# Cross-attention over channels: order of the first weight load, a third bank for the scores, and two operations of VectorE moved

### What is the reference?

```python
q = conv1(x, to_q_w, to_q_b)
k = conv1(source, to_k_w, to_k_b)
k = jnp.einsum('bdm,mk->bdk', k, proj_k)          # v the same
scores = jnp.einsum('bdhn,bdhk->bhnk', qh, kh) / DH ** 0.5    # 16 heads, DH 8, N 512, K 128
prob = jax.nn.softmax(scores, axis=-1)
msg = conv1(jnp.einsum('bhnk,bdhk->bdhn', prob, vh).reshape(b, D, N), merge_w, merge_b)
h = conv1(jnp.concatenate([x, msg], axis=1), mlp_w1, mlp_b1)
h = relu(bn_gamma * (h - bn_mean) * rsqrt(bn_var + BN_EPS) + bn_beta)
x = x + conv1(h, mlp_w2, mlp_b2)
...
# the feed-forward part that follows needs, for each of its three weights (1792 x 512):
d = w - base
coeff = jnp.mean(jnp.abs(d))
W = base + coeff * jnp.sign(d)
```

### What does the change do?

The first load of `SW` and `SB` is issued after the packing of the second queries and the last loads of x, instead of before both. The scores of batches 1 to 7 use three PSUM banks (bank A, which also takes the queries and the turned maxima, joins 0 and 1 from the fifth score on), and wait for the maximum three before; a table places two of them in steps 9 and 13, so that the last is issued at step 17 instead of 19. `dve_fold` keeps its two reads of PSUM in the middle of slot 0; its four dependent operations go behind the sums at the slot's end. The LayerNorm into `XN` moves from the sixteenth maximum of a slot to the eighth.

```diff
--- before.py
+++ after.py
@@ -208,7 +208,8 @@
 
     sem, ps, fe, ffn = s.sem, s.ps, s.front, s.ffn
     Q, KB, VE = s.Q, s.KB, s.VE
-    HL, J, LAG, DEPTH = 4, 16, 4, 12
+    HL, J, DEPTH = 4, 16, 12
+    SCORES_IN = {4: (0,), 5: (1,), 6: (2,), 7: (3,), 8: (4,), 9: (5, 6), 10: (7,), 11: (8,), 12: (9,), 13: (10, 11), 14: (12,), 15: (13,), 16: (14,), 17: (15,)}
     SCALE = 8 ** -0.5
     PV, A, X = (4, 5), 6, 7
     x_in = [sem(f"x_in{b}") for b in range(NB)]
@@ -244,6 +245,10 @@
 
         return 2 + b if not symbolic(b) and b < 2 else A
 
+    def scores_bank(b, j):
+
+        return (A, 0, 1)[(j - 4) % 3] if j >= 4 and has_before(b, 1) else j % 2
+
     def sums_bank(b):
 
         return 3 if has_after(b, 1) else PV[1]
@@ -332,9 +337,13 @@
         if q == 0:
             pe.wait_ge(q_packed[g], (b + 1) * 48)
             pe.wait_ge(kb_ready, 4 * b + g + 1)
-        if j >= 2:
+        if j >= 4 and has_before(b, 1):
+            pe.wait_ge(s_taken, b * J + j - 2)
+            if j == 4:
+                pe.wait_ge(qlo_done, min(b + 2, NB))
+        elif j >= 2:
             pe.wait_ge(s_taken, b * J + j - 1)
-        nc.tensor.matmul(ps[:, j % 2, :], Q[0:96, p, g, q * P:(q + 1) * P], KB[0:96, p, g, :], start=True, stop=True).then_inc(s_ready, 1)
+        nc.tensor.matmul(ps[:, scores_bank(b, j), :], Q[0:96, p, g, q * P:(q + 1) * P], KB[0:96, p, g, :], start=True, stop=True).then_inc(s_ready, 1)
 
     def pe_max_turn(pe, b):
         pe.wait_ge(max_split, b + 1)
@@ -512,7 +521,7 @@
         dve.wait_ge(s_ready, b * J + j + 1)
         if j == 0:
             dve.wait_ge(max_split, b)
-        nc.vector.tensor_reduce(s.mx[:, q, g, 0:HL], ps[:, j % 2, :].rearrange("p (h k) -> p h k", h=HL), AX.X, ALU.max).then_inc(s_taken, 1)
+        nc.vector.tensor_reduce(s.mx[:, q, g, 0:HL], ps[:, scores_bank(b, j), :].rearrange("p (h k) -> p h k", h=HL), AX.X, ALU.max).then_inc(s_taken, 1)
         if j == J - 1:
             dve.wait_ge(s_taken, (b + 1) * J)
             dve.wait_ge(max_turned, b)
@@ -551,17 +560,20 @@
         nc.vector.scalar_tensor_tensor(s.X[:, b, :], ps[:, tail_bank(b, 2), :], s.cols0[:, 7:8], s.X[:, b, :], ALU.add, ALU.add).then_inc(res_done, 1)
 
     def dve_fold(dve):
-
-        link = linked(dve, bn_chain)
+        dve.wait_ge(fold_ready, 1)
+        nc.vector.tensor_tensor(s.bn[:, 4:6], s.cols0[:, 16:18], ps[:, X, 256:258], ALU.add).then_inc(bn_chain, 1)
+        nc.vector.tensor_copy(s.weff[:, :], ps[:, X, 0:256]).then_inc(fold_taken, 1)
+
+    def dve_fold_rest(dve):
         c = s.cols0
-        dve.wait_ge(fold_ready, 1)
         dve.wait_ge(bn_rstd, 1)
-        link(nc.vector.tensor_tensor(s.bn[:, 4:6], c[:, 16:18], ps[:, X, 256:258], ALU.add))
-        nc.vector.tensor_copy(s.weff[:, :], ps[:, X, 0:256]).then_inc(fold_taken, 1)
-        link(nc.vector.tensor_tensor(s.bn[:, 2:4], s.bn[:, 0:2], c[:, 8:10], ALU.mult))
-        link(nc.vector.tensor_tensor(s.bn[:, 6:8], s.bn[:, 4:6], c[:, 12:14], ALU.subtract))
-        link(nc.vector.tensor_tensor(s.bn[:, 8:10], s.bn[:, 6:8], s.bn[:, 2:4], ALU.mult))
-        link(nc.vector.tensor_tensor(s.bn[:, 10:12], s.bn[:, 8:10], c[:, 10:12], ALU.add))
+        nc.vector.tensor_tensor(s.bn[:, 2:4], s.bn[:, 0:2], c[:, 8:10], ALU.mult).then_inc(bn_chain, 1)
+        dve.wait_ge(bn_chain, 2)
+        nc.vector.tensor_tensor(s.bn[:, 6:8], s.bn[:, 4:6], c[:, 12:14], ALU.subtract).then_inc(bn_chain, 1)
+        dve.wait_ge(bn_chain, 3)
+        nc.vector.tensor_tensor(s.bn[:, 8:10], s.bn[:, 6:8], s.bn[:, 2:4], ALU.mult).then_inc(bn_chain, 1)
+        dve.wait_ge(bn_chain, 4)
+        nc.vector.tensor_tensor(s.bn[:, 10:12], s.bn[:, 8:10], c[:, 10:12], ALU.add).then_inc(bn_chain, 1)
 
     def pool_keys(pool, b, p):
         if b < 2:
@@ -601,10 +613,10 @@
             load_x(sp, 2)
             for to, of in late_loads:
                 sp.dma_start(to, of).then_inc(late_in, 16)
-            side.sp(sp, 0, 0)
             pack(sp, 1, range(4))
             for b in range(3, NB):
                 load_x(sp, b)
+            side.sp(sp, 0, 0)
             pack_keys(sp)
             sp.wait_ge(k_packed, 192)
             sp.wait_ge(v_done, 4)
@@ -702,11 +714,12 @@
 
             def slot(b, p):
                 tail, ahead, next_scores = has_before(b, 1), has_after(b, 2), has_after(b, 1)
-                for j in range(J + LAG):
+                for j in range(J + 2):
                     if j < J:
                         pe_turned(pe, b, p, j)
-                    if j >= LAG and next_scores:
-                        pe_scores(pe, b + 1, 1 - p, j - LAG)
+                    if next_scores:
+                        for n in SCORES_IN.get(j, ()):
+                            pe_scores(pe, b + 1, 1 - p, n)
                     if not has_after(b, 1):
                         if j in (6, 8, 10, 12, 14):
                             ffn.pe_turn(pe, j // 2 - 3)
@@ -887,7 +900,9 @@
                             dve_fold(dve)
                     if j == J - 1:
                         dve_sums(dve, b)
-                    if j == J - 1 and has_after(b, 3):
+                        if not has_before(b, 1):
+                            dve_fold_rest(dve)
+                    if j == 7 and has_after(b, 3):
                         nc.vector.tensor_scalar(s.XN[:, b + 3, :], s.X[:, b + 3, :], s.mv[:, b + 3, 0:1], s.rstd[:, b + 3, :], ALU.subtract, ALU.mult).then_inc(xn_made, 1)
             for b in range(NB):
                 slot(b, b % 2)
```

### What did one profiled run look like?

One profiled execution on the slowest core, in us unless ns is written; L12 is line 12 of the kernel. 1 busy time (PEld: TensorE's weight loads), 2 busy tenths in 40 slices (PEclk: granted clock), 3 DMA queues, 4 the chain that ended last, 5 costly groups with the idle time before them and its releaser, 6 DMA issues. The chain is left out here.

```text
span 874.3 us, 11382 instructions
## 1 busy us (share of the span) xinstructions
PE 803.7 (92%) x3830; PEld 538.3 (62%) x3830; DVE 592.6 (68%) x1049; ACT 347.9 (40%) x594; POOL 237.3 (27%) x301
## 2 busy tenths in 40 slices
PE   7779799999799999998999999998888999999987
PEld 6534444444488877886887446867654666565545
DVE  4775777776668888896556713776466766776563
ACT  2556577778342222223332334321333434334310
POOL 3355355550222222212120011114021322231221
PEclk9988999999999999999999999999999999999999
DMA  8775455512131222215220920003411101110000
GB/s 224 251 222 174 165 181 181 180 37 97 49 104 51 95 94 96 96 56 186 96 96 25 405 106 1 1 1 93 123 53 38 30 20 48 50 37 13 13 13 24
DMA packets 34165, 83.55 MB, mean 96 GB/s; under 512 B 7298, under 2 KB 13188, under 8 KB 31012
## 3 DMA queue, kind: packets, MB, share of 16 engines
q1 hardware_dynamic: 31216, 79.28, 27.5%
q10 hardware_dynamic: 2900, 3.66, 1.4%
HBM read 65.47 MB, written 2.10 MB: 77 GB/s over the span
## 5 line engine op out<-in xcount | busy, mean ns | idle before, releaser
L936 POOL TENSOR_TENSOR RW<-RW,RB 128x1024 f32<-128x1024 f32 (+1 forms) x28 | 54.2, 1939 | 179.4 <-DMA RB<-in_base 170.3
L515 DVE TENSOR_REDUCE mx<-ps 128x4 f32<-128x512 f32 x128 | 83.1, 686 | 26.8 <-PE ps L337 26.5
L454 ACT ACTIVATE PT<-ps 128x512 f32<-128x512 f32 x128 | 73.5, 598 | 44.3 <-PE ps L360 43.5
L990 ACT ACTIVATE WH<-RB 128x1024 fp32r<-128x1024 f32 (+1 forms) x28 | 23.7, 847 | 143.4 <-DVE RB L1004 110.2
L360 PE MATMUL ps<-Q,KB 128*128 128x512 f32 x128 | 70.4, 555 | 8.9 <-DVE rrep L534 7.8
L1035 PE MATMUL ps<-XH,WH 128*128 128x512 f32 x208 | 65.1, 394 | 0.6 <-DVE WLO L1010 0.4
L337 PE MATMUL ps<-KB,Q 96*128 96x512 f32 x128 | 53.5, 433 | 12.3 <-DVE mx L515 8.1
L1035 PE MATMUL ps<-XLO,WH 128*128 128x512 f32 x208 | 64.1, 389 | 0.0
L1035 PE MATMUL ps<-XH,WLO 128*128 128x512 f32 x208 | 64.1, 389 | 0.0
L2112 POOL TENSOR_TENSOR be_var<-be_mv,eps 128x1 f32<-128x1 f32 x40 | 7.8, 195 | 207.2 <-DVE be_mv L1997 207.1
L1010 DVE TENSOR_TENSOR WLO<-RB,WH 128x1024 fp32r<-128x1024 f32 (+1 forms) x28 | 32.2, 1149 | 41.4 <-ACT WH L990 41.4
(11 more groups left out here) (341 smaller groups left out, 1809.6 us busy)
## 6 DMA issues: line engine op xcount, KB each, us to landing
SW<-in_w SPq DMA_DIRECT2D x7, 1536.0 KB, 6.6
SB<-in_base SPq DMA_DIRECT2D x7, 1536.0 KB, 10.4
Q<-QH SPq DMA_DIRECT2D x120, 64.0 KB, 2.0
RW<-in_w SPq DMA_DIRECT2D x14, 512.0 KB, 3.7
RB<-in_base SPq DMA_DIRECT2D x14, 512.0 KB, 4.5
Q<-QL SPq DMA_DIRECT2D x60, 64.0 KB, 2.0
RW<-in_w SPq DMA_DIRECT2D x14, 256.0 KB, 2.9
RB<-in_base SPq DMA_DIRECT2D x14, 256.0 KB, 3.3
```

Of the source, the lines that this page charges most:

```text
L454: nc.scalar.activation(s.PT[:, j % DEPTH, :], ps[:, 2 + j % 2, :], ACT.Exp, scale=SCALE).then_inc(exp_done, 1)
L515: nc.vector.tensor_reduce(s.mx[:, q, g, 0:HL], ps[:, j % 2, :].rearrange("p (h k) -> p h k", h=HL), AX.X, ALU.max).then_inc(s_taken, 1)
L936: self.nc.gpsimd.tensor_tensor(part(s.RW, first, p), part(s.RW, first, p), part(s.RB, first, p), ALU.subtract).then_inc(self.diff_done, 1)
```

### How fast was the old version?

| what | value |
|---|---|
| time, median of 3 | 874.43 us (873.42 to 876.59) |
| profiled execution | 877.14 us, its span 874.3 us |
| mean granted TensorE clock | 0.977 |
| busy over the span | TensorE 92%, VectorE 68%, ScalarE 40%, GpSimd 27% |
| 40 to 60 us | TensorE busy 7.98 and 6.14 of 10 us each, clock 1.00 and 0.89 |
| 60 to 80 us | TensorE busy 18.22 us, clock 0.71 |
| 80 to 100 us | TensorE busy 13.38 us, clock 0.91 |
| 120 to 140 us | TensorE busy 19.05, VectorE 14.71, ScalarE 15.91 us, clock 1.00 |
| 300 to 320 us (feed-forward) | TensorE busy 19.88 us, clock 1.00 |

### Did it help?

The kernel now needs 1.1% less time.

| | before | after |
|---|---|---|
| time, median of 8 each | 875.67 us (873.42 to 877.36) | 864.93 us (860.36 to 872.26) |
| ratio to before | | 0.9885, 95% interval 0.985 to 0.9919 |
| profiled execution, its span | 877.14 us, 874.3 us | 862.51 us, 860.4 us |
| mean granted clock in it | 0.977 | 0.984 |
| VectorE and TensorE busy, 80 to 100 us | 15.87 and 13.38 us | 16.44 and 18.52 us |

The change is faster by 1.15% by the ratio, and by 10.7 us by the medians. The time was forecast as 858 us; the measured 864.93 us lies inside the range of 852 to 866, near its slow end.

The account below looks back on a forecast made before the run. In-order TensorE was taken to bound the attention. Slot 0 5.5, half clock 1.5, slot 2 7.2 and boundaries 2.4 us sum to 16.6 us saved, so 858 us, range 852 to 866.

Parts of the forecast that it names:

- Slot 2: Start of slot 2: LayerNorm no longer meets GpSimd's subtraction, so 5.7 us go, plus about 1.5 us of half clock; 7.2 us.
- Slot 0: Slot 0: x ahead of 3 MB of weights and the batch-norm chain off the maxima, less what comes back; net 5 to 6 us.
- x arrive sooner: Slot 0: VectorE idled 4.14 us for the last x; with x ahead of weights its maxima begin about 4 us earlier.
- the batch-norm chain leave the maxima: Slot 0: the chain that ended at 58.26 us and held the scores 3.30 us leaves the maxima.
- a meeting of the moved LayerNorm with the subtraction: Slot 0, eighth maximum near 46 us: GpSimd still subtracts, so the moved LayerNorm waits 2 to 3 us.
- the chain at its new place: End of slot 0: the batch-norm chain, about 1.5 us, now stands ahead of the inverses that slot 1 needs.
- run 1 us sooner: Slot 0: GpSimd's subtraction, 43.18 to 49.94 us before the change, was to come perhaps 1 us earlier after it.
- Half clock: TensorE's half-clock stretch, 59 to 71 us, cost about 3 us more; 1 to 2 us counted as regained, 1.5 in the sum.
- Boundaries: Later slot boundaries: earlier scores remove the 1.55 us wait before the turned maxima; counted 0.4 us in six slots, 2.4 us.
- The load order: Slot 0: loading the last x ahead of 3 MB of weights lets its maxima begin about 4 us earlier.

### Why was the prediction right on the time and wrong on slot 0?

**Main cause.** The kernel got faster, 875.67 to 864.93 us, because one VectorE instruction, the LayerNorm of a later x (the `tensor_scalar` into `XN`), no longer starts while GpSimd runs its 6.7 us subtraction at the end of slot 1. It took 6.57 us there and held the reciprocals of the softmax sums behind it, and TensorE idled 5.67 us; moved to the eighth maximum it takes 0.54 us, and the slot behind is 7.07 us shorter. That move alone in the kernel before gives 0.9923 of the time (0.9891 to 0.9954). Everything else in the change without that move gives 0.9999 (0.9972 to 1.0026). The whole change gives 0.9885 (0.985 to 0.9919), so about 3 us by the ratios come from the rest together with the move. In whole times they are not shown, as the intervals overlap. In the profiles the whole change is 2.7 us shorter than the move alone from slot 0 to slot 7 (159.61 against 162.30 us), 1.1 of it in slot 1 and 1.7 in slots 2 to 6.

**Why it waited.** The instruction is blocked for the length of the GpSimd instruction that runs when it starts. With the same subtraction cut into three instructions it took 2.27 us instead of 6.57, and the kernel 0.9948 of its time (0.9923 to 0.9974). The Trainium skill, page "SBUF — State Buffer", section "Who interferes with whom", states the same rule: a `tensor_scalar` in a two-port mode and a GpSimd instruction take a shared port pair, whoever issues first keeps it for the whole instruction, and the other fully blocks. The traces here agree with it: 6.57 and 5.34 us, each ending 0.29 us behind the subtraction it had run into, 2.27 us where that instruction was a third as long, and 0.53 to 0.55 us everywhere else.

**Slot 2, forecast 7.2 us, measured 7.07.** The LayerNorm ended with the subtraction and TensorE waited behind it; both were to go with the move to the eighth maximum. They did: TensorE's wait is 0.30 us instead of 5.67, and a stretch at half clock, 3.4 us from 95.4 us on, is gone.

**Slot 0, forecast 5.5 us, measured 1.03.** This step failed. The forecast had x arrive sooner (4 us) and the batch-norm chain leave the maxima (3.3 us), and took off 2 to 3 us for a meeting of the moved LayerNorm with the subtraction and 1.5 us for the chain at its new place. These terms add up to 2.8 to 3.8 us and not to the 5 to 6 that the forecast drew from them. What they measured:

- The waits that were to go went. VectorE waits 0.22 us for the last x instead of 4.14. Counted from ScalarE's copy of the row of maxima that opens the slot, the first maximum begins after 6.33 us instead of 9.15, so 2.8 us sooner, and not 4, as it then waits 1.17 us for TensorE. The chain takes 0.7 us at its new place. With the LayerNorm of slot 0 back at the slot's end, slot 0 takes 23.28 us instead of 30.26, 7.0 less.
- The meeting was mis-sized. The moved LayerNorm took 5.34 us, TensorE waited 3.67 us for the maximum behind it, and slot 0 is 5.95 us longer with the LayerNorm there than at the slot's end (29.23 against 23.28). That is the term that failed. The eighth maximum ended at 48.0 us and not near 46, and the subtraction, which was to run 1 us sooner, ran 3.1 us later than before, from 46.31 to 53.02 us. Its weights are now loaded last, but that alone does not fix its start: over eight profiles it began at 43.61 to 46.31 us with the load moved and at 42.74 to 44.06 with the load in its old place. So this profile shows a late case. With a start at 43.61 us and everything else as it is, the LayerNorm would be held 2.7 us less, an estimate from these starts.
- The slot's end grew. The last two operations of the maxima, on 128 x 64, now run beside GpSimd's product of the keys and take 0.84 and 0.99 us instead of 0.20 and 0.22.

**What even that would have given.** Slot 0 cannot pass on its whole gain. When it ends sooner, slot 1 waits for the packed queries of the next batch, which SyncE issues behind 3 MB of weights: with the LayerNorm of slot 0 at the slot's end they took 8.3 us to land, and ScalarE waited 2.6 us for them. Of 5.95 us won in slot 0, 3.7 were given back in slot 1. With half of those weights left out the queries landed in 4.5 us and slot 1 took 24.0 instead of 26.7 us. The whole time did not show it (0.9867 of the kernel before, against 0.9871). The Trainium skill, page "DMA: Bandwidth & Descriptors", section "Queues, rings and completion order", says that on each DMA engine descriptors are consumed in ring order, and these landing times agree with it.

**Half clock, forecast 1.5 us, not measured by itself.** By the granted clock in the trace, in the changed kernel TensorE ran at half clock for 6.8 us from 54.8 us on, behind its wait of 3.67 us in slot 0, and for 3.4 us from 65.0 us on; before it was 13.7 us in one stretch from 57.8 us on. Slot 1 is 2.14 us shorter, but no run shows how much of that the clock gives. Half clock alone does not set the length of slot 1: in three other kernels of this study, each with 6.8 us of it there, the slot took 26.66, 24.93 and 24.03 us.

**Boundaries, forecast 0.4 us in each of six slots, measured 0.32 to 0.46 us in slots 3 to 6.** The size was right for these four, 1.44 us together; in slots 1 and 2 it cannot be told from the larger changes. The reason given was wrong: scores that end earlier were to remove the wait before the turned maxima, and that wait grew from 1.55 to 1.7 us. The maxima end earlier, but so early that the operation behind them meets GpSimd's product of the keys: 1.03 us instead of 0.22. The three banks and the table were not run alone. That they give these 0.3 us is read from slot lengths: slots 3 to 5 take 21.63 to 21.67 us in each kernel that has them and 21.95 to 21.97 in each that has not. In whole times it does not stand out.

**The load order, counted for 4 us.** With the first load of the feed-forward weights back at its old place the kernel took 863.10 us, ratio 0.9888 (0.9854 to 0.9922), the same as with it moved. With it back VectorE waits 4.16 us for x, but the subtraction ends at 49.84 us and the LayerNorm begins at 50.49, clear of it. With it moved the wait for x goes and the meeting comes. So the 4 us were won and lost again: slots 0 and 1 take 52.16 us together in the one and 52.20 in the other.

In short, the time fell inside the range, 1.1 us from its slow end, with 10.7 us measured of 16.6 forecast. The largest term, slot 2, was right in size and mechanism. The next, slot 0, gave 1.0 us of 5.5, because the cost of the meeting there, counted at 2 to 3 us, was 5.95.

### What carries over to other kernels?

When a VectorE instruction lasts ten times its usual length and ends with a GpSimd instruction, move one of the two or cut the GpSimd one into parts; the profile counts the blocked time as busy time, so look for it in durations and not in waits. Before moving an instruction, lay its new place beside every long GpSimd instruction as the change itself will shift them, since a moved transfer moves the work that waits for it. And when a stage is to end sooner, ask what the next stage takes from a queue: small urgent transfers behind large early ones can set its real start.

### What did the runs show of the hardware that was not expected?

A small operation is held just as a large one is. The subtraction of the maxima's halves, 128 x 64, took 0.22 us alone and 0.99 to 1.04 us beside GpSimd's product of the keys, whose four instructions take about 1.0 us each; the cast ahead of it took 0.20 us alone and up to 0.84 in the kernel after. The batch-norm chain of the kernel before was slow for the same reason: its operations on 128 x 2 ran beside that product and took 0.96 us each. In the kernel before:

```profile
54.22 4.03 POOL L574 TENSOR_TENSOR KB<-KP,mask 96x512 fp32r<-96x512 f32 x4 [4.29 <-DMA KP<-SB]
...
55.30 0.96 DVE L562 TENSOR_TENSOR bn<-bn,cols 128x2 f32<-128x2 f32 x1
```

In the kernel after, with no GpSimd instruction beside them, they take 0.16 us:

```profile
63.85 0.16 DVE L574 TENSOR_TENSOR bn<-bn 128x2 f32<-128x2 f32 x1
```

VectorE instructions that read PSUM ran through the long subtraction untouched: in the kernel after, the two message products from 70.12 us on, while the subtraction of 65.14 to 71.86 us ran, took 0.38 us each, and as much at 198.53 us, where no subtraction ran.

The time varies by over 1% between executions of one kernel: 860.36 to 872.26 us over 8 after the change, and 871.15 to 882.57 over 23 of the kernel before. The slowest had the lowest mean granted clock, 0.973 against 0.986 for the fastest after the change, and 0.969 against 0.982 before. The meeting in slot 0 is not what makes it vary, as the kernel without it took 859.66 to 870.21 us. What lowers the clock in some executions was not found.
